# First experts: the silu-times-up product goes back into its PSUM bank, and both halves are formed inside the unit

## What was changed

The SBUF tile of the product is gone: VectorE writes the product over the up projection, in its PSUM bank, and both halves are made from there. The high and the low half of unit f are formed within unit f's own steps on both engines. A weight split or the split of the tokens that stood elsewhere moves between or behind these steps, and TensorE may refill a pair of banks only when the low half of the unit two before it has been formed.

```diff
@@ -863,7 +863,6 @@
         parts = [[c.split(f"ews{i}_{n}", [P, F]) for n in range(3)] for i in range(2)]
         tokensT = [c.split(f"etokT{i}", [D, CAP]) for i in range(2)]
         silu = [c.sb(f"esilu{i}", [P, CAP]) for i in range(2)]
-        hidden = [c.sb(f"ehidden{i}", [P, CAP]) for i in range(2)]
         hid = [c.split(f"ehid{i}", [P, FT, CAP]) for i in range(2)]
         down_out = c.sb("edownT", [D, CAP])
         result = [c.sb(f"eresult{i}", [P, NT, D]) for i in range(2)]
@@ -891,6 +890,10 @@
 
         def up_bank(f, which):
             return g.psum[:, 2 * (f % 2) + which, 0:CAP]
+
+        def hidden(f):
+
+            return up_bank(f, 1)
 
         def down_ps(i):
             return g.psum[:, 5 + i % 2, 0:CAP]
@@ -969,7 +972,7 @@
                 if f == 0:
                     wait(act, down_done, e - 1)
                 act.wait_ge(mult_done, e * FT + f + 1)
-                act.copy(hid[i % 2].hi[:, f, :], hidden[f % 2][:]).then_inc(hid_hi, 1)
+                act.copy(hid[i % 2].hi[:, f, :], hidden(f)).then_inc(hid_hi, 1)
 
             def store(turn, i):
 
@@ -982,21 +985,18 @@
                 e = turn * 2 + i
                 for f in range(FT):
                     n = e * FT + f
-                    if f == 0:
-                        hidden_high(turn, i - 1, FT - 1)
-                        if ahead:
-                            split_weight(turn, i + 1, 0)
                     act.wait_ge(up_done, n + 1)
                     wait(act, mult_done, n - 1)
                     act.activation(silu[f % 2][:], up_bank(f, 0), ACT.Silu).then_inc(silu_done, 1)
-                    if f == 0:
+                    if f == 0 and ahead:
+                        split_weight(turn, i + 1, 0)
+                    if f == 1 and ahead:
+                        tokens_hi(turn, i + 1)
+                    if f == 2:
                         split_weight(turn, i, 2)
-                    else:
-                        hidden_high(turn, i, f - 1)
+                    hidden_high(turn, i, f)
                     if f == 1 and ahead:
                         split_weight(turn, i + 1, 1)
-                    if f == 1 and ahead:
-                        tokens_hi(turn, i + 1)
                     if f == 3:
                         store(turn, i - 2)
 
@@ -1004,7 +1004,6 @@
                 split_weight(0, 0, n)
             tokens_hi(0, 0)
             turns(step, act)
-            hidden_high(E // 2, -1, FT - 1)
             for i in range(2):
                 store(E // 2, i - 2)
 
@@ -1038,7 +1037,7 @@
                 if before(turn, i):
                     return
                 dve.wait_ge(hid_hi, (turn * 2 + i) * FT + f + 1)
-                dve.tensor_tensor(hid[i % 2].lo[:, f, :], hidden[f % 2][:], f32(hid[i % 2].hi[:, f, :]),
+                dve.tensor_tensor(hid[i % 2].lo[:, f, :], hidden(f), f32(hid[i % 2].hi[:, f, :]),
                                   ALU.subtract).then_inc(hid_lo, 1)
 
             def step(turn, i, ahead=True):
@@ -1047,16 +1046,13 @@
                     n = e * FT + f
                     if f == 0:
                         copy_down(turn, i - 2)
-                        hidden_low(turn, i - 1, FT - 1)
+                    dve.wait_ge(silu_done, n + 1)
+                    dve.tensor_tensor(hidden(f), silu[f % 2][:], up_bank(f, 1), ALU.mult).then_inc(mult_done, 1)
                     if f == 2:
                         copy_result(turn, i - 2)
-                    dve.wait_ge(silu_done, n + 1)
-                    wait(dve, hid_lo, n - 1)
-                    dve.tensor_tensor(hidden[f % 2][:], silu[f % 2][:], up_bank(f, 1), ALU.mult).then_inc(mult_done, 1)
-                    if f == 2 and ahead:
+                    hidden_low(turn, i, f)
+                    if f == 1 and ahead:
                         tokens_lo(turn, i + 1)
-                    if f > 0:
-                        hidden_low(turn, i, f - 1)
 
             for i in range(2):
                 dve.sem_inc(stored[i], CREDIT)
@@ -1066,7 +1062,6 @@
             dve.tensor_tensor(parts[0][1].lo, raw[0][1][:], f32(parts[0][1].hi), ALU.subtract).then_inc(up_w_lo, 1)
             tokens_lo(0, 0)
             turns(step, dve)
-            hidden_low(E // 2, -1, FT - 1)
             for i in range(2):
                 copy_down(E // 2, i - 2)
                 copy_result(E // 2, i - 2)
@@ -1112,7 +1107,7 @@
                 pe.wait_ge(turned_lo, e + 1)
                 for f in range(FT):
                     n = e * FT + f
-                    wait(pe, mult_done, n - 1)
+                    wait(pe, hid_lo, n - 1)
                     for which in range(2):
                         last = matmul3(pe, up_bank(f, which), parts[i][which][:, f * P:(f + 1) * P], tokensT[i])
                     last.then_inc(up_done, 1)
```

## The computation

```python
# xe: tokens dispatched into slots, (E=8, cap=320, D=128); F = 512
h = jax.nn.silu(jnp.einsum('ecd,edf->ecf', xe, W1)) * jnp.einsum('ecd,edf->ecf', xe, W3)
ye = jnp.einsum('ecf,efd->ecd', h, W2)
yp = ye[experts, jnp.minimum(pos_safe, cap - 1)]
wk = weights * kept.astype(weights.dtype)
out = jnp.zeros((T, D), x.dtype).at[tokens].add(wk[:, None] * yp)
```

## The kernel as it stood

| | before |
|---|---|
| measured time, median of 3 runs | 557.33 us (556.96 to 558.25) |
| the profiled execution's own time | 557.31 us |
| its span | 555.6 us |
| mean granted TensorE clock, share of full | 0.931 |
| busy in the span: PE, DVE, ACT, POOL | 88%, 73%, 58%, 47% |
| the changed stage (first to last product) | 241.2 to 292.4 us |
| VectorE busy, 266 to 273 us | 6.24 of 7.00 us |
| ScalarE busy, 266 to 273 us | 5.19 of 7.00 us |
| TensorE busy, 266 to 273 us, granted clock 1.00 | 6.95 of 7.00 us |

### One profiled run, no edit

The page is one execution under the profiler, slowest core; times in us unless marked ns, Lnnn a source line. Parts: engine busy times, 40 slices in busy tenths (PEclk is TensorE's granted clock), DMA queues, the critical chain, the costliest instruction groups (busy, mean ns, idle before and its releaser), DMA issues. The chain is left out here.

```text
span 555.6 us, 9593 instructions
## 1 busy us (share of the span) xinstructions
PE 488.8 (88%) x2996; PEld 427.7 (77%) x2996; DVE 403.0 (73%) x792; ACT 321.7 (58%) x691; POOL 259.3 (47%) x226
## 2 busy tenths in 40 slices
PE   8879999999999789479997955976578999999996
PEld 5869999999999678468885624876556788888885
DVE  3768888788888688558893355899649677777776
ACT  3657666666666434467762645677247565656552
POOL 0615565655655325545553743877502444345510
PEclk9889999999999957879997986999779999999999
DMA  8121000000000130135512785332000423332101
GB/s 242 51 64 32 1 2 2 1 0 0 0 0 0 39 114 33 62 92 166 174 47 74 223 227 158 91 97 87 2 0 17 125 88 96 94 94 85 46 3 38
DMA packets 48775, 38.45 MB, mean 69 GB/s; under 512 B 4070, under 2 KB 41510, under 8 KB 48742
## 3 DMA queue, kind: packets, MB, share of 16 engines
q1 hardware_dynamic: 42733, 33.19, 20.2%
q10 hardware_dynamic: 4984, 2.75, 1.9%
q0 software_dynamic: 1024, 2.10, 1.3%
HBM read 28.76 MB, written 9.27 MB: 68 GB/s over the span
## 5 line engine op out<-in xcount | busy, mean ns | idle before, releaser
L425 POOL TENSOR_TENSOR sb_weights<-sb_weights,sb_rden 128x616 f32<-128x616 f32 x64 | 77.7, 1214 | 65.9 <-DVE sb_rden L526 65.9
L1738 DVE TENSOR_TENSOR sb_fhidden<-sb_fsilu,ps_all 128x512 f32<-128x512 f32 x64 | 43.9, 685 | 31.8 <-ACT sb_fsilu L1668 28.4
L1546 POOL TENSOR_TENSOR sb_fws_lo<-sb_expert_w,sb_fws_hi 128x512 fp32r<-128x512 f32 x22 | 33.9, 1540 | 66.5 <-ACT sb_fws_hi L1543 65.7
L513 DVE TENSOR_REDUCE sb_neg_max<-ps_all 128x1 f32<-128x616 f32 x64 | 51.1, 799 | 12.6 <-PE ps_all L80 12.3
L1668 ACT ACTIVATE sb_fsilu<-ps_all 128x512 f32<-128x512 f32 x64 | 38.1, 597 | 32.8 <-PE ps_all L80 32.3
L501 ACT ACTIVATE sb_weights<-ps_all,sb_neg_max 128x616 f32<-128x616 f32 x64 | 50.6, 790 | 5.6 <-DVE sb_neg_max L513 5.2
L78 PE MATMUL ps_all<-sb_xn2T_hi,sb_fws_hi 128*128 128x512 f32 x128 | 51.3, 401 | 2.8 <-DVE sb_fhidden L1738 2.7
L1725 DVE TENSOR_TENSOR sb_fhid_lo<-sb_fhidden,sb_fhid_hi 128x512 fp32r<-128x512 f32 x64 | 53.0, 827 | 0.8 <-ACT sb_fhid_hi L1656 0.7
L79 PE MATMUL ps_all<-sb_xn2T_lo,sb_fws_hi 128*128 128x512 f32 x128 | 50.2, 392 | 0.0
L80 PE MATMUL ps_all<-sb_xn2T_hi,sb_fws_lo 128*128 128x512 f32 x128 | 50.1, 392 | 0.0
L1656 ACT CAST sb_fhid_hi<-sb_fhidden 128x512 fp32r<-128x512 f32 x64 | 39.5, 617 | 15.3 <-DVE sb_fhidden L1738 15.3
(11 more groups left out here) (298 smaller groups left out, 1594.2 us busy)
## 6 DMA issues: line engine op xcount, KB each, us to landing
sb_expert_w<-in_L_ffn_W_dram SPq DMA_DIRECT2D x24, 256.0 KB, 3.3
values<-sb_vstage SPq DMA_DIRECT2D x16, 308.0 KB
sb_vraw<-values SPq DMA_DIRECT2D x8, 576.0 KB, 4.2
sb_spread<-mix SPq DMA_DIRECT2D x8, 512.0 KB, 4.8
sb_expert_w<-in_L_ffn_w_gate_dram SPq DMA_DIRECT2D x8, 256.0 KB, 4.3
sb_expert_w<-in_L_ffn_w_up_dram SPq DMA_DIRECT2D x8, 256.0 KB, 4.7
sb_expert_w<-in_L_ffn_w_down_dram SPq DMA_DIRECT2D x8, 256.0 KB, 5.5
expert_in<-sb_zeros SPq DMA_DIRECT2D x8, 160.0 KB, 7.8
```

Source lines behind the costliest of these rows:

```text
L425: pool.tensor_tensor(w, w, rden[:, u % 4:u % 4 + 1].to_broadcast([P, KEYS]), ALU.mult).then_inc(norm_done, 1)
L513: dve.tensor_reduce(neg_max[:, s % 2:s % 2 + 1], scores(s), AX.XY, ALU.max, negate=True).then_inc(max_done, 1)
L1738: dve.tensor_tensor(hidden[u % 2][:], silu[u % 2][:], up_bank(u, 1), ALU.mult).then_inc(mult_done, 1)
```

## On the chip

The kernel needs nearly the same time, 0.41% more.

| | before | changed |
|---|---|---|
| median time, 22 runs each | 557.14 us (553.94 to 559.75) | 559.82 us (556.58 to 562.59) |
| ratio | | 1.0041, 95% interval 1.0022 to 1.0060 |
| profiled execution's span | 555.6 us | 557.8 us |
| first product to the start of the last result copy | 55.76 us | 58.30 us |

The changed kernel is 0.41% slower, about 2.3 us (0.0041 times 557.14). The last line of the table is the stage itself, from the start of expert 0's first product to the start of the last copy of a result on VectorE; it grew by 2.54 us in the two profiled executions, about as much as the measured difference (the medians themselves lie 2.7 us apart).

The account below looks back on a forecast made before the run. Four dependent steps per unit on ScalarE and VectorE, releasing TensorE, were taken to bound the first experts. Middle even, minus 0.7 us at the first experts, plus 1.5 at the last: plus 0.8, 558.1 us, range 555.8 to 560.4.

Parts of the forecast that it names:

- the six middle experts even: Between the first experts and the last: the changed kernel was to take about as long per expert as before, 6.66 against 6.71 us.
- 6.66 us per expert: Middle experts: two-unit loops, 6.5 us per expert, plus about 0.2 us for splitting weight 1 and tokens.
- its own terms: Two-unit loop: silu to product 0.49, to high half 0.52, to low half 0.48, to weight load 0.54, to next silu 1.26 us.
- forecast with its end as plus 1.5: Last expert, last product to last product: from 5.17 to about 6.6 us, with its drain behind it, plus 1.5 us.
- the loop over two units: TensorE refills a unit's banks only after the low half of the unit two before: about 3.2 us per loop.
- no stall to lose: Last expert: no work ahead and no stall that the change could remove, so the two-unit loop lengthens it from 5.17 us.
- forecast as minus 0.7: First two experts: the stalls go and the product comes about 0.7 us earlier.
- The removed cost: VectorE's low half, 1.48 to 1.55 instead of 0.48 us once per expert with GpSimd busy: about 1.0 us times 7 goes.
- The forecast's strongest way to the other side: Release costs less because TensorE has other work queued; experts shorten towards TensorE's 6.0 us, 553.5 us in all; faster had chance 0.22.

## Afterwards

### Why the direction was right and the size too small

The forecast was plus 0.8 us, 558.1 us, with a chance of 0.40 for slower and 0.38 for within 0.2%; the kernel became 0.41% slower (0.22 to 0.60%), about 2.3 us, at 559.82 us. The range, 555.8 to 560.4 us, held it, but the loss at the stores, about 1.4 us, wasn't among the forecast's terms. With the stores issued by another engine the same kernel could not be told from the one before, so that the forecast had the direction right is partly luck.

**The main cause.** The high and the low half of a unit were moved into that unit's own steps, and ScalarE's issue of the stores, which had stood beside a long wait, now delays the next expert's first silu: about 1.4 us of the stage. The rest is mostly the last expert and the end behind it, 1.7 us longer, less 0.8 us gained in the first. The four dependent steps of a unit (silu, product, high half, low half) now run one behind the other on two engines, where before one unit's halves filled the waits of the next. By the traces the experts' stage went from 55.76 to 58.30 us, plus 2.54 us, in these pieces.

- *The store of the results, about 1.4 us, missing from the forecast.* The forecast called the six middle experts even; they took 41.61 us where they had taken 40.00 us. ScalarE issues two DMAs for each finished expert. Before, it did so beside a silu and a high half and in a wait of 1.4 us for a product that was itself delayed. In the changed kernel the two issues, 0.8 to 1.15 us, stand behind an expert's last high half and straight in front of the next expert's first silu, which at the first store began 1.90 us after TensorE's first matmul instead of 1.26 us. With the stores issued by SyncE the middle experts came back to 40.23 us and the stage to 56.90 us, and the kernel took 557.81 us, ratio 1.0001 (0.9984 to 1.0017) to the kernel before. So the estimate of the compute steps in the middle, 6.66 us per expert, was right (6.65 to 6.78 us with the stores away, 6.71 in the mean), though its own terms, 0.49, 0.52, 0.48, 0.54 and 1.26 us, add to 3.29 us per two units and not to the 3.2 it went on with. The step that failed was to cost ScalarE by its compute instructions alone: the store's issue was put at nothing. The profile doesn't count issuing as busy, and names TensorE as what the silu waited for. The other 0.2 us of the middle remain with the stores away; no run splits them between the new order and the late release.
- *Was it the place or the engine?* With the store moved ahead of the last high half, still on ScalarE, the stage took 57.28 us in the trace, so by the traces the place is most of it. That kernel's time was no better than the changed one's, 559.39 us, ratio 1.0053 (1.0030 to 1.0077). What lies outside the stage varies by 3 us between single profiled executions (span less the time from the first product to the first gather: 494.4 to 497.4 us in the kernel before, the changed one and the two with the stores moved, where it is the same code), more than the 1.0 us sought. That the store's price is paid in the stage is shown by two runs; that it is all of the difference between the timed kernels isn't, and whether the engine that issues the stores matters outside the stage stays open.
- *The last expert, plus 1.36 us, forecast with its end as plus 1.5: the size right, the reason mostly not.* The forecast blamed the loop over two units that the late release of the banks makes. That loop is there, 3.18 and 3.25 us in this expert where about 3.2 was forecast, but taking it away gives back little: with the order changed, the product in SBUF and the release early, units still followed each other at 1.41 us at best: 0.51 us from product to high half, 0.49 us to the low half, 0.41 us to the next product. That is the floor of the in-unit order. The late release shows in one gap of that expert, 1.79 us against 1.41 us, and 1.77 us with the product in SBUF and the release late. So roughly 1.0 us is the order and 0.4 us the release. The forecast also said that this expert had no stall to lose; one of its low halves had taken 0.95 us instead of 0.48 us before. The split rests on gaps of one expert, one trace of each kernel, with 0.67 us of another wait taken out by arithmetic.
- *The end of the stage, plus 0.33 us, forecast within the 1.5.* The split of the last expert's down weights moved from its first unit to its third. GpSimd's low half of them starts at 292.56 us, and TensorE waits 0.64 us for it before the last twelve down matmuls. The last three of these began at 295.32 us, though their low half was done at 294.81 us, so up to 0.5 us could be laid to it. This is read from the trace; no run undid it.
- *The first expert, minus 0.76 us, forecast as minus 0.7: right.* No low half is longer than the rest any more.

The trace of the changed kernel at its last expert, GpSimd's low half and TensorE's wait:

```profile
292.56 1.29 POOL L928 TENSOR_TENSOR sb_ews_lo<-sb_expert_w,sb_ews_hi 128x512 fp32r<-128x512 f32 x1 [4.83 <-ACT sb_ews_hi L961]
...
293.90 0.41 PE L78 MATMUL ps_all<-sb_ehid_hi,sb_ews_hi 128*128 128x320 f32 x1 [0.64 <-POOL sb_ews_lo L928]
```

**The removed cost was real, and bigger than forecast once the order is new.** With the order new and the product back in SBUF, all else equal, the stage took 68.70 us instead of 58.30 us and the kernel 570.21 us. The low half then reads two SBUF tiles, and where it met GpSimd forming a weight's low half it took up to 1.66 us instead of 0.49 us and ended about 0.34 us after GpSimd's work; that now happened twice in most experts, since the low halves fell into GpSimd's busy time more often. The old order met GpSimd once per expert. The forecast's strongest way to the other side was 553.5 us, with the lost waits showing in full. It did not come, and the store alone isn't the reason: with the stores issued by SyncE the six middle experts still took 40.23 us, no less than the 40.00 us before. So the new order and the late release together took all that the lost waits gave back there; which of them did it, no run separates.

The Trainium skill, "SBUF — State Buffer", section "SBUF: two separate sides", says that VectorE with two SBUF inputs and GpSimd reading SBUF exclude each other for a whole instruction. The traces agree: 1.57 us for a low half with two SBUF inputs that met GpSimd's work, 0.49 us for each of the 32 that read PSUM in the changed kernel, some of them while GpSimd works (292.93 us, beside GpSimd's 292.56 to 293.85 us).

**Neither half of the change works alone.** The PSUM bank in the old order took 591.57 us, since the banks' release then follows the next unit's product, a loop of 2.60 us per unit. The new order with the product in SBUF and an early release took 571.78 us.

### What to carry to other kernels

When steps are put in a new order, list everything an engine issues, DMA starts and their waits too, and ask of each what it stood behind before and what stands behind it now: the long wait that is removed may have been where that work was free. A buffer released by a later step needs two checks, the loop that this release closes and the floor of the dependent chain when nothing else fills it; measure the second with the release left early. Cut a stage into pieces at one recurring instruction and compare piece by piece: here the first piece that got clearly longer was the one behind the first store.

### What the runs showed of the hardware

- Two DMA issues took 0.79 to 1.15 us of ScalarE's queue, and the silu behind them began 0.1 to 0.5 us after their end. The Trainium skill, "DMA: Bandwidth & Descriptors", section "Issuing engines are not separate DMA queues", says that issuing from several engines saves only the issuing time, which is usually small beside the transfer. The traces agree as far as the transfer goes: one issue took 0.32 to 0.60 us, and 2.5 to 5.8 us passed from issue to landing. But for this kernel it was not small: with the issues on SyncE the stage was 1.4 us shorter, 1.0 us of it by the place in ScalarE's order alone.
- A product written to PSUM and read back from there cost next to nothing in the instructions' own times: the product took 492 ns instead of 487, the high half 427 instead of 460, the undisturbed low half 492 instead of about 485.
